# The transition from attention to the experts reordered, and keys and values projected ahead of the pair's queries

## What was changed

In the attention stage TensorE projects keys and values of a tile before the pair's queries, and ScalarE copies them in that order. For the last tiles, the rows of the first two expert blocks and the next weights are loaded before the copy of the last group's first half is issued; the first block's rows are turned and its first two hidden pieces made within the last slot, the third before the last projection. VectorE splits three pieces ahead of the last residual, and `rows_lo(1)` and the writes of x1 go behind `find_slots`. The placement matmuls stand behind two outputs instead of three. In the expert blocks with k = 1 the next rows are turned before the last output, and no longer before the first. Buffers are allocated in another order, so that the hidden pieces lie over attention buffers that are free by then.

```diff
@@ sync: of_group @@
+            if not more:
+                sp.wait_ge(zero_st, 16 * EMPTY_DMAS)
+                for half in range(SPG):
+                    sp.wait_ge(sc_done[half], 16 * TOPK * TPS * HALF_G)
+                load_rows(0, 0, 0)
+                load_rows(1, 1, 1)
+                load_w1(1)
+                load_w2(1)
             keep_x1(SPG * g, 0)
         groups(sp, of_group)
...
-        load_rows(0, 0, 0)
-        load_rows(1, 1, 1)
-        load_w1(1)
-        load_w2(1)
         keep_x1(LAST, 1)
@@ scalar @@
                     if left > 2:
+                        k_out(n + 2, (t + 2) % TPS)
+                        v_out(n + 2, p if t < 2 else 1 - p, (t + 2) % TPS)
                         if t % 2 == 0:
                             q_out(half + 1, (t + 2) // 2 % 2)
-                        k_out(n + 2, (t + 2) % TPS)
-                        v_out(n + 2, p if t < 2 else 1 - p, (t + 2) % TPS)
                         kt_out(n + 2)
...
+                    if end and p == 1 and t == 3:
+                        rows_hi(0)
                     y_copy(n)
...
-            if not last:
+            if not last and k != 1:
                 rows_hi(n + 1)
             for j in range(BLK_G):
+                if k == 1 and j == BLK_G - 1:
+                    rows_hi(n + 1)
                 weighted(n, k, j)
...
-        rows_hi(0)
-        act.wait_ge(resid, TILES)
+        groups(act, of_group)
         for f in range(FT):
             gelu(0, f)
         route_exp(G - 1)
@@ tensor: slot @@
                 if n % 2 == 0:
                     pe.wait_ge(xlo, n // 2 + 2)
-                    queries(n + 2)
...
                 new_keys(n + 2)
                 new_values(n + 2)
+                if n % 2 == 0:
+                    queries(n + 2)
...
+                if n == TILES - 1:
+                    pe.wait_ge(s_done, 2 * TILES)
+                    turn_rows(0, 0, 1)
                 project(n - 1)
...
+            if n == TILES - 1:
+                hidden(0, 0, 0, 0)
+                hidden(0, 0, 0, 1)
...
-            if loads is not None:
+            if loads is not None and k != 1:
                 turn_rows(n + 1, k + 1, loads)
             for j in range(BLK_G):
+                if loads is not None and k == 1 and j == BLK_G - 1:
+                    turn_rows(n + 1, k + 1, loads)
                 outputs(n, k, e, j)
...
-        turn_rows(0, 0, 1)
+        for n in range(-2, TILES):
+            slot(n)
+        hidden(0, 0, 0, 2)
         pe.wait_ge(resid, TILES - 1)
         project(TILES - 1)
-        for f in range(FT):
+        for f in range(3, FT):
             hidden(0, 0, 0, f)
         turn_rows(1, 1, 1)
-        for j in range(0, 3):
+        for j in range(0, 2):
             outputs(0, 0, 0, j)
         places(G - 1)
-        outputs(0, 0, 0, 3)
+        for j in range(2, BLK_G):
+            outputs(0, 0, 0, j)
@@ vector @@
                     if t == 3 and p == 1:
+                        if end:
+                            rows_lo(0)
                         write_x1(g, 0)
...
         y_lo(TILES - 1)
-        rows_lo(0)
-        residual(LAST, 1, 3, ln)
         slot_tokens(0, 0, 0, 1)
         dve.sem_inc(hid_done, 2)
         split_hidden(0, 0)
+        split_hidden(0, 1)
+        split_hidden(0, 2)
+        residual(LAST, 1, 3, ln)
         variance(dve, ln, norm[1])
-        split_hidden(0, 1)
+        split_hidden(0, 3)
         inverse_root(dve, ln, norm[1])
+        split_hidden(0, 4)
         scale_logits(1, ln)
         shift_logits(rt, ln)
-        for f in range(2, FT):
+        for f in range(5, FT):
             split_hidden(0, f)
-        rows_lo(1)
         choose_first(G - 1, rt)
-        write_x1(G - 1, 1)
         choose_second(G - 1, rt)
         find_slots(G - 1, rt)
+        write_x1(G - 1, 1)
+        rows_lo(1)
         slot_tokens(1, 1, 1, 1)
```

More of the change, by code:

```diff
@@ L187, in layer @@
         att = Space(nc, scope)
-        cmask = att.sb("cmask", [P, P])
         average = att.sb("average", [P, P])
@@ L194, in layer @@
         wv_hi, wv_lo = att.sb("wv_hi", [P, KD, D + E], F32R), att.sb("wv_lo", [P, KD, D + E], F32R)
-        wo = att.sb("wo", [P, KD, D + E])
-        wo_hi, wo_lo = att.sb("wo_hi", [P, KD, D + E], F32R), att.sb("wo_lo", [P, KD, D + E], F32R)
         woT = att.sb("woT", [P, KD, KD, P])
-        x_sb = [att.sb(f"x_sb{p}", [P, TPS, D + E]) for p in range(SPG)]
         xin = [att.sb(f"xin{p}", [P, TPS, D]) for p in range(SPG)]
@@ L202, in layer @@
         xT_lo = [att.sb(f"xT_lo{i}", [P, KD, PAIR], F32R) for i in range(2)]
+        q_exp = att.sb("q_exp", [P, KD, 2, PAIR])
+        kT = att.sb("kT", [P, KD, P])
+        s_sb = [att.sb(f"s_sb{i}", [P, 4, KD, 2, P]) for i in range(2)]
+        cmask = att.sb("cmask", [P, P])
+        wo = att.sb("wo", [P, KD, D + E])
+        wo_hi, wo_lo = att.sb("wo_hi", [P, KD, D + E], F32R), att.sb("wo_lo", [P, KD, D + E], F32R)
+        x_sb = [att.sb(f"x_sb{p}", [P, TPS, D + E]) for p in range(SPG)]
         qT = [att.sb(f"qT{i}", [P, KD, PAIR]) for i in range(2)]
-        q_exp = att.sb("q_exp", [P, KD, 2, PAIR])
         k_nat = [att.sb(f"k_nat{i}", [P, D]) for i in range(RING)]
         v_pad = [att.sb(f"v_pad{i}", [P, HEADS // 2, 4, HD]) for i in range(RING)]
-        kT = att.sb("kT", [P, KD, P])
-        s_sb = [att.sb(f"s_sb{i}", [P, 4, KD, 2, P]) for i in range(2)]
         kv_sb, kv_sum, kv_none = (att.sb(name, [P, KD, 32]) for name in ("kv_sb", "kv_sum", "kv_none"))
@@ L219, in layer @@
     hid_hi, hid_lo = m.sb("hid_hi", [P, FT, 512], F32R), m.sb("hid_lo", [P, FT, 512], F32R)
+    hid = [m.sb(f"hid{i}", [P, 512]) for i in range(2)]
     for hi, lo, name, shape in ((w1_hi, w1_lo, "w1", [P, KD, F]), (w2_hi, w2_lo, "w2", [P, FT, D])):
@@ L222, in layer @@
         lo.append(m.sb(f"{name}_lo1", shape, F32R))
-    hid = [m.sb(f"hid{i}", [P, 512]) for i in range(2)]
     y = [m.sb(f"y{i}", [P, BLK_G, D]) for i in range(2)]
@@ L353, in keep_x1, with load_rows, load_w1, load_w2 @@
             sp.dma_start(place, x1g[:, TPS * p:TPS * (p + 1), 0:D]).then_inc(x1_cp[p], 16)
+        def load_rows(n, k, e):
+            half = k // 2
+            if not (isinstance(n, int) and n < 2):
+                sp.wait_ge(in_ps, KD * (n - 1))
+                sp.wait_ge(to_done, 2 * (n - 1))
+            sp.dma_start(rows[k % 2][:, :, :], of(slot_rows, e)[:, BLK_G * half:BLK_G * (half + 1), :]
+                         ).then_inc(rows_ld[k % 2], 16)
+        def load_w1(e):
+            sp.wait_ge(w1_done, PIECES * e)
+            sp.dma_start(w1_raw[:, :, :], of(w1_v, e)).then_inc(w1_ld, 16)
+        def load_w2(e):
+            sp.wait_ge(w2_done, PIECES * e)
+            sp.dma_start(w2_raw[:, :, :], of(w2_v, e)).then_inc(w2_ld, 16)
         def load_xin(s, p):
@@ L657, in _ @@
         act.wait_ge(v_zero, RING)
-        q_out(0, 0)
         k_out(0, 0)
         v_out(0, 0, 0)
+        q_out(0, 0)
         kt_out(0)
@@ L689, in of_group @@
                         kv_copy(s, t)
+                    if end and p == 1 and t == 3:
+                        rows_hi(0)
                     y_copy(n)
-        groups(act, of_group)
         def split_hi(ld, raw, hi, e, i, done):
@@ L956, in slot @@
                 scores(n + 2)
-        for n in range(-2, TILES):
-            slot(n)
         def turn_rows(n, k, loads):
@@ L1208, in of_group @@
             assert first(g) or rt.n == RT_STEPS, rt.n
-        causal(0, 0)
-        groups(dve, of_group)
         def split_lo(raw, hi, lo, i, hi_done, n, done):
@@ L1261, in _ @@
         rt, ln = Chain(dve, rt_step, RT_STEPS * (G - 1)), Chain(dve, ln_step, FIRST_LN + LN_STEPS * (SEQS - 1))
+        causal(0, 0)
+        groups(dve, of_group)
         y_lo(TILES - 1)
-        rows_lo(0)
-        residual(LAST, 1, 3, ln)
         slot_tokens(0, 0, 0, 1)
```

## What the kernel has to compute

```python
W = jnp.cumsum(jnp.einsum('blhd,blhe->blhde', K, V), axis=1)
Y = jnp.einsum('blhd,blhde->blhe', Q, W).reshape(Bv, Lv, Dv) @ Wo
x = _layernorm(x + Y)
probs = softmax(einsum('gth,he->gte', xg, w_router))
_, idx = top_k(probs, 2)
priority = cumsum(expert_mask) * expert_mask - 1      # place within expert and group
h = gelu(einsum('gech,ehf->gecf', expert_in, wi))
out = einsum('gech,gtec->gth', einsum('gecf,efh->gech', h, wo), combine)
x = _layernorm(x + out)
```

## Baseline

| | |
|---|---|
| median of 3 runs | 910.0 us (909.97 to 912.02) |
| profiled execution, its own time | 912.5 us |
| span of the profiled execution | 910.7 us |
| PE (TensorE) busy | 805.9 us, 88% |
| DVE (VectorE) busy | 582.0 us, 64% |
| ACT (ScalarE) busy | 383.7 us, 42% |
| POOL (GpSimd) busy | 357.2 us, 39% |
| PE busy from 60 to 440 us (attention) | 357.9 of 380 us, clock 1.00 |
| PE busy from 440 to 480 us | 25.35 of 40 us, clock 0.90 |
| PE busy from 480 to 490 us | 9.28 of 10 us, clock 0.54 |
| PE busy from 520 to 530 us | 0.25 of 10 us, clock 0.50 |
| PE busy from 560 to 820 us (experts) | 259.51 of 260 us, clock 1.00 |

### One profiled run, no edit

The page is one execution under the profiler, slowest core; times in us unless marked ns, Lnnn a source line. Parts: engine busy times, 40 slices in busy tenths (PEclk is TensorE's granted clock), DMA queues, the critical chain, the costliest instruction groups (busy, mean ns, idle before and its releaser), DMA issues. The chain is left out here.

```text
span 910.7 us, 22788 instructions
## 1 busy us (share of the span) xinstructions
PE 805.9 (88%) x8976; PEld 698.5 (77%) x8976; DVE 582.0 (64%) x1399; ACT 383.7 (42%) x892; POOL 357.2 (39%) x367
## 2 busy tenths in 40 slices
PE   6999999999999999999858579999999999999920
PEld 5777777778787787777647479998999899999920
DVE  2467877778686786877747505654566555655945
ACT  4444545445454444445213314443444434433335
POOL 3453173452726437174470653332233223332220
PEclk9999999999999999999987979999999999999975
DMA  9912131232312323021150182364136414427289
GB/s 313 339 49 72 49 97 54 91 94 71 101 45 75 93 86 105 26 96 49 49 191 24 45 206 27 92 164 94 20 92 163 94 19 92 117 24 208 24 249 328
DMA packets 86334, 96.23 MB, mean 106 GB/s; under 512 B 7038, under 2 KB 82084, under 8 KB 86256
## 3 DMA queue, kind: packets, MB, share of 16 engines
q1 hardware_dynamic: 70896, 77.74, 26.6%
q0 software_dynamic: 15360, 17.35, 10.8%
HBM read 51.91 MB, written 52.04 MB: 114 GB/s over the span
## 5 line engine op out<-in xcount | busy, mean ns | idle before, releaser
L570 POOL DMA_INDIRECT sums<-y,to x64 | 111.1, 1736 | 238.5 <-ACT y L717 213.9
L1053 DVE TENSOR_TENSOR s_sb<-bS,cmask 128x1024 f32<-128x1024 f32 x128 | 150.4, 1216 | 9.3 <-PE bS L841 8.1
L497 POOL DMA_INDIRECT slots<-x1g,idx_g x128 | 126.3, 987 | 62.6 <-issue 36.9
L709 ACT ACTIVATE hid<-bS 128x512 f32<-128x512 f32 x128 | 76.2, 598 | 100.6 <-PE bS L778 94.0
L776 PE MATMUL bS<-inT_hi,w_lo 128*128 128x512 f32 x256 | 103.1, 403 | 6.8 <-ACT hid L709 6.7
L1235 DVE CAST hid_hi<-hid 128x512 fp32r<-128x512 f32 x128 | 57.0, 445 | 71.0 <-ACT hid L709 69.8
L777 PE MATMUL bS<-inT_lo,w_hi 128*128 128x512 f32 x256 | 101.9, 398 | 0.0
L778 PE MATMUL bS<-inT_hi,w_hi 128*128 128x512 f32 x256 | 101.8, 398 | 0.0
L1237 DVE TENSOR_TENSOR hid_lo<-hid,hid_hi 128x512 fp32r<-128x512 f32 x128 | 89.7, 701 | 4.4
L1217 DVE TENSOR_TENSOR w_lo<-w_raw,w_hi 128x512 fp32r<-128x512 f32 x52 | 34.6, 690 | 69.6 <-ACT w_hi L699 69.6
L1067 DVE TENSOR_TENSOR r<-bV,x_sb 128x264 f32<-128x264 f32 x64 | 27.7, 432 | 78.9 <-PE bV L778 78.8
(11 more groups left out here) (166 smaller groups left out, 2074.8 us busy)
## 6 DMA issues: line engine op xcount, KB each, us to landing
slots<-rows SPq DMA_DIRECT2D x16, 544.0 KB, 9.6
rows<-slots SPq DMA_DIRECT2D x16, 544.0 KB, 5.9
x_sb<-in_L_attn_X SPq DMA_DIRECT2D x16, 512.0 KB, 4.1
w_raw<-in_L_ffn_wi SPq DMA_DIRECT2D x8, 1024.0 KB, 7.5
w_raw<-in_L_ffn_wo SPq DMA_DIRECT2D x8, 1024.0 KB, 5.8
sums<-x1g SPq DMA_DIRECT2D x16, 512.0 KB, 3.4
xin<-in_L_attn_X SPq DMA_DIRECT2D x15, 512.0 KB, 5.5
x<-sums SPq DMA_DIRECT2D x5, 1024.0 KB, 6.9
```

What stands on the lines that cost most here:

```text
L497: pool.indirect_dma_start(slots, bass.IndirectOffsetOnAxis(ap=idx_g[:, j:j + 1], axis=0), x1g[:, half * TPS + t, :], None, bounds_check=la ...
L570: pool.indirect_dma_start(sums, bass.IndirectOffsetOnAxis(ap=to[k % 2][:, j:j + 1], axis=0), y[k % 2][:, j, :], None, compute_op=ALU.add). ...
L709: act.activation(hid[f % 2][:, :], bH[f % 2], ACT.Gelu_apprx_tanh).then_inc(gelu_done, 1)
L1053: dve.tensor_tensor(s_sb[r % 2][:, 2 * half:2 * half + 2, :, :, :].rearrange("p i h j q -> p (i h j) q"), bS[half][:, :, :].rearrange("p i ...
```

## On the chip

The kernel now needs 3.7% less time.

| | before | after |
|---|---|---|
| median | 911.0 us (909.97 to 912.12, 4 runs) | 877.3 us (875.24 to 878.87, 4 runs) |
| ratio, 95% interval | | 0.963 [0.9614, 0.9645] |
| profiled execution, own time | 912.5 us | 875.2 us |
| its span | 910.7 us | 873.5 us |

The change makes the kernel faster by 33.7 us. The two profiled executions lie 37.2 us apart, since that of before took longer than any of its four timed runs and that of after is its shortest: where the traces are compared, 3.5 us of their difference is such scatter.

What follows compares the result with a forecast made beforehand. The prediction took TensorE to bound the attention stage, and the last group's routing, scatters and third block's row load to bound the transition. 17 us from the keys' wait plus 22 at the transition made 39: 871 us, range 860 to 887.

Steps and rivals of the forecast that it cites:

- The wait for ScalarE's copy of the keys is worth 22 us, 17 after what comes back.: Attention stage: TensorE's wait, about 0.69 us a pair, goes over 32 pairs; some returns as waits for kT or VectorE.
- the prediction's rival: Transposed keys hold scores back over 0.8 us a pair, three splits keep the scatters in place: 915 us; chance of slower 0.03.
- The path is the last group's routing, its scatters and the load of the third block's rows.: Transition: this chain sets the time; TensorE idles 14.8 us for the third block's rows, 5.8 us for the first's.
- The first hidden matmuls in the last slot fill gaps and bring the exponential forward by 10 to 12 us.: Last attention slot: early hidden matmuls fill gaps, bringing the last gelu and the exponential queued behind it forward 10 to 12 us.
- The ranking no longer waits and the placement stands behind two outputs.: Transition: ranking skips the next rows' split, placement one 2.9 us output; with the earlier exponential, scatters start about 14 us earlier.
- Three outputs, 8.6 us, move ahead of the wait for the third block's rows.: Transition: three of the second block's four outputs run before that wait; with the earlier scatters, 22 us.
- the transition: From attention to expert blocks: scatters about 14 us earlier and 8.6 us of outputs moved, together 22 us.

## Review

### Why the time fell by 33.7 us, and where the prediction was right and wrong

The forecast was 871 us with a range of 860 to 887, and 877.3 us was measured. The main cause is the order of projections: with keys and values projected ahead of the queries, and nothing else changed, the kernel went from 911.6 to 887.5 us (ratio 0.9744 [0.9725, 0.9763]). The new places of the buffers gave back 4.2 us of that (891.7 us), and the reordered transition took off 14.3 us more, down to 877.3. Of these 14.3 us the later turning of the next rows is 6.7 us, measured by undoing it, and the early load of the first rows 4.3 us, measured on the kernel before; no run isolates the other 3.3.

- **The wait for ScalarE's copy of the keys is worth 22 us, 17 after what comes back.** The mechanism was right, the term was too small: 24.1 us instead of 17. Between the last projection matmul and the next output projection 1.04 us a pair went, not the 0.69 us of the wait's row, because the matmuls around that wait also start further apart than the 0.12 us of a stream. Waits for the transposed keys did come back, 1.2 us, but only once in a group, ahead of the placement matmuls, 8.1 us in all. The scores, which the prediction's rival saw held back, waited 2.9 us for them in all, against 1.2 us in the kernel before.
- **Nothing for the buffers.** The prediction has no term for the new allocation order. With the projections reordered, the new order alone raised the time from 887.5 to 891.7 us: the query matmuls start 0.118 instead of 0.113 us apart on average, both at a granted clock of 1.00. What the places do to them is open: in the kernel before, with the old places and the queries first, they start 0.118 us apart as well. By the Trainium skill ("TensorE: Matmul & The Clock Gate", section "Wait — 56ns, not 53.3ns?") back-to-back matmuls of N columns start N / 2.4 GHz plus about 2.5 ns apart once the clock is at its upper level, 109 ns for 256 columns as an estimate. Of the measured distances 0.113 us is near it and 0.118 us further off.
- **The path is the last group's routing, its scatters and the load of the third block's rows.** Right. Loading the first rows early, alone, left the later wait at 14.8 us and took 4.3 us off the time; the scatters still take 22 us. They don't run quite without a break, as the prediction had it: before as after, 2.2 us lie between the first and the second, and 0.3 us between the others.
- **The first hidden matmuls in the last slot fill gaps and bring the exponential forward by 10 to 12 us.** This is the step that failed. With these pieces put back behind the last slot the kernel took 876.1 us, the same as 877.3, and the exponential started at 465.2 instead of 465.1 us. Measured from the copy of tile 60's output, the end of the steady attention loop, the whole change brought the exponential forward by 6.7 us (41.7 against 48.5 us), and the early load of the first rows by itself gave 5.8. TensorE has idle time there, but it does not set the end: VectorE splits the pieces and computes the norm while GpSimd splits the next weights, and a cast that takes 0.42 us alone took 1.52 us. With GpSimd's split left out, the indices of the last group's slots came 5.7 us earlier and the time fell to 869.8 us; the kernel before has the same split, so this is what still holds the path, and no part of the 33.7 us. The Trainium skill has this in "SBUF — State Buffer", section "Who interferes with whom": an operation of VectorE with two SBUF inputs contends with one of GpSimd that reads SBUF. By the same section of the Trainium skill an operation of VectorE in a two-port mode contends with GpSimd too, and the one that comes second "fully blocks". The trace agrees: VectorE's step of the norm with two inputs of four columns, 0.16 us without the split, took 1.14 us and ended 0.02 us after GpSimd's subtraction; one with a single input took 1.20 us instead of 0.17.
- **The ranking no longer waits and the placement stands behind two outputs.** By the traces right and small, though no run undid it alone: from the exponential to the indices it is 7.5 us instead of 10.1. With it the scatters started 9.3 us earlier relative to the attention loop, not 14.
- **Three outputs, 8.6 us, move ahead of the wait for the third block's rows.** Right: with only this undone TensorE's wait grew from 3.5 to 12.2 us and the kernel took 884.0 us, 6.7 more. The 8.6 us of outputs were worth 6.7 us in the medians and 9.0 us between the two traces.

That the sum came within 6.3 us was in part luck, since errors met: 7 us too little for the projections, 8 too much for the transition, and 4 for the buffers not foreseen.

### What to carry to other kernels

When an in-order engine empties two banks of matmul results, fill first the one that is needed first. Price a wait by the start-to-start distance around it with and without the wait; here that was 1.04 us where the wait's row said 0.67. Before filling an engine's gaps at a stage border, find the engine on which the chain runs. Here that was VectorE beside GpSimd, and TensorE's filled gaps bought nothing, while work moved under an unavoidable wait, and a load issued earlier, did. Whoever must reorder allocations to make buffers overlap should time the new layout by itself.

### What the runs showed of the hardware that was not expected

- With the queries projected last, where the buffers lie changed the rate of matmuls of the same shapes: 12 query matmuls over 1.25 or 1.30 us, 3.9 us up to the output of tile 60 and 4.2 us in the time. With the queries projected first and the old places they took 1.40 us.
- While GpSimd subtracted 128x512 operands, single operations of VectorE on 128x4 operands took 1.14 to 1.23 us instead of 0.16 or 0.17.
